# Layer 2: cross-attention and low-rank feed-forward as one stage instead of two

**Profiler page.** How to read it: one execution, slowest core, us unless ns; L and a number is a source line. 1 busy time by engine, 2 the same in 40 slices (tenths; PEclk the granted TensorE clock), 3 DMA queues, 4 the chain that set the end, 5 groups by cost and what they waited for, 6 DMA issues and landing times. The chain is left out here.

```text
span 2207.7 us, 34060 instructions
## 1 busy us (share of the span) xinstructions
PE 1956.6 (89%) x12515; PEld 1501.4 (68%) x12579; DVE 1183.6 (54%) x2356; ACT 920.2 (42%) x1881; POOL 536.6 (24%) x957
## 2 busy tenths in 40 slices
PE   5995996787688889999999899799899899999997
PEld 4663885576546656666666588656688688888897
DVE  4773223438726368888888634467534543223232
ACT  4221002323355568888888623233332332222232
POOL 0012322330024322222222333301223132221222
PEclk9997996589899999999999999899999899999999
DMA  3004552000033864433332130210000444655684
GB/s 99 1 1 138 167 151 53 28 18 2 1 34 92 230 168 96 96 80 82 82 83 71 38 95 1 32 41 1 15 1 1 159 142 146 196 175 159 186 283 162
DMA packets 169668, 198.94 MB, mean 90 GB/s; under 512 B 43627, under 2 KB 139906, under 8 KB 163360
## 3 DMA queue, kind: packets, MB, share of 16 engines
q1 hardware_dynamic: 157840, 183.67, 28.5%
q0 software_dynamic: 10944, 13.03, 3.2%
q10 hardware_dynamic: 720, 0.07, 0.0%
HBM read 162.45 MB, written 36.70 MB: 90 GB/s over the span
## 5 line engine op out<-in xcount | busy, mean ns | idle before, releaser
L3045 DVE TENSOR_REDUCE l3s_mx<-banks 128x1 f32<-128x1024 f32 x256 | 308.4, 1215 | 26.8 <-PE banks L2941 26.2
L1295 PE MATMUL banks<-l3f_xrt,l3f_w 128*128 128x256 f32 (+1 forms) x1536 | 275.5, 340 | 1.5 <-issue 1.5
L1295 PEld LDWEIGHTS banks<-l3f_xrt,l3f_w 128*128 128x128 f32 x1536 | 248.1, 191 | 26.9 <-issue 1.7
L2941 PE MATMUL banks<-l_stack 128*128 128x512 bf16 x960 | 250.1, 382 | 10.3 <-PEq L44 7.5
L1580 DVE TENSOR_SCALAR l3f_sg<-banks 128x256 f32<-128x256 f32 (+1 forms) x192 | 71.9, 374 | 280.1 <-PE banks L1295 280.1
L1362 ACT ACTIVATE l3f_sg<-l3f_sg 128x256 f32<-128x256 f32 (+1 forms) x192 | 72.3, 376 | 201.8 <-DVE l3f_sg L1580 201.8
L3036 ACT ACTIVATE x_features<-banks,l3s_mx 128x1024 f32<-128x1024 f32 x128 | 142.5, 1113 | 25.4 <-DVE l3s_mx L3045 24.4
L2941 PEld LDWEIGHTS banks<-l_stack 128*128 128x128 bf16 x1024 | 100.7, 98 | 75.8 <-issue 11.5
L3036 ACT ACTIVATE xn_tokens<-banks,l3s_mx 128x1024 f32<-128x1024 f32 x128 | 142.5, 1113 | 19.2 <-DVE l3s_mx L3045 19.1
L1308 PE MATMUL banks<-l3f_w,l3f_ht 128*128 128x256 f32 x624 | 138.5, 379 | 0.0
L2957 PE MATMUL banks<-ident,xn_tokens 128*128 128x128 f32 x832 | 120.5, 277 | 17.9 <-DVE l_shared L3008 9.9
(11 more groups left out here) (551 smaller groups left out, 3551.2 us busy)
## 6 DMA issues: line engine op xcount, KB each, us to landing
l3f_w<-in_L_ffn_gate_up_w_dram SPq DMA_DIRECT2D x24, 2048.0 KB, 8.3
l3f_w<-in_L_ffn_down_w_dram SPq DMA_DIRECT2D x24, 1024.0 KB, 7.5
l0f_w<-in_L_ffn_W_dram SPq DMA_DIRECT2D x16, 1024.0 KB, 7.4
l_stack<-l_q_part SPq DMA_DIRECT2D x64, 256.0 KB, 6.2
l_stack<-l_k_part SPq DMA_DIRECT2D x64, 256.0 KB, 12.4
l_q_part<-l_stack SPq DMA_DIRECT2D x24, 256.0 KB, 3.0
l_k_part<-l_stack SPq DMA_DIRECT2D x24, 256.0 KB, 3.7
l_values<-l_shared SPq DMA_DIRECT2D x16, 256.0 KB, 3.8
```

Source lines behind the costliest of these rows:

```text
L1295: last = nc.tensor.matmul(ps[:, f % 4, h * PAIR:h * PAIR + size(t)], w1_sb[:, p, dc, h * FF + f * P:h * FF + (f + 1) * P], xrt[:, p, dc, 0 ...
L2941: last = nc.tensor.matmul(ps[:, 2 * (v % SCORES) + h, :], stack[p][0][s][:, r, si * P:(si + 1) * P], stack[p][1][s][:, r, h * 512:(h + 1) ...
L3045: nc.vector.tensor_reduce(mx[:, v % RING:v % RING + 1], ps[:, 2 * (v % SCORES):2 * (v % SCORES) + 2, :].rearrange("p a n -> p (a n)"), AX_ ...
```

**Timings so far.**

- median time: 2205.1 us
- span of the profiled execution: 2207.7 us
- TensorE (PE) busy: 1956.6 us, 89%
- VectorE (DVE) busy: 1183.6 us, 54%
- ScalarE (ACT) busy: 920.2 us, 42%
- GpSimd (POOL) busy: 536.6 us, 24%
- first store of the low-rank stage (l2f_pr): at 612.01 us

**Reference program.**

```python
x = x + tanh(g_xattn[2]) * L2_xattn(layernorm(x), ctx, Wq, Wkv, Wo)
x = x + tanh(g_ffn[2])   * L2_ffn(layernorm(x), U1, V1, b1, U2, V2, b2)

def L2_xattn(x, z, Wq, Wkv, Wo):       # 16 heads of 16, 64 keys
    Q = (x @ Wq.T).reshape(B, xN, 16, 16)
    KV = (z @ Wkv.T).reshape(B, zN, 2, 16, 16)
    K, V = KV[:, :, 0], KV[:, :, 1]
    attn = softmax(einsum('bqhd,bkhd->bhqk', Q, K) * 16 ** -0.5)
    return einsum('bhqk,bkhd->bqhd', attn, V).reshape(B, xN, 256) @ Wo.T

def L2_ffn(x, U1, V1, b1, U2, V2, b2): # rank 64, hidden width 1024
    return (gelu(x @ U1 @ V1 + b1) @ U2) @ V2 + b2
```

**Modification.** The two stages become one block with 14 passes. The feed-forward of a pair runs behind its attention in the same loop: a pass j has the turn of the normalised tokens of pair j-3 (j-4 before), the first rank of j-3, the hidden layer of j-4 in two halves, the second rank and the output of j-5, and the second residual add and norm of j-6. Scores and hidden layer share banks 0 to 3; the first rank and the low-rank output share bank 5, and the second rank bank 4, with the turned probabilities. GELU stands between the exponentials on ScalarE. The feed-forward's weights are fetched at the start of the merged block, followed by those of layer 3, and VectorE and GpSimd wait for them at the top of their programs. The buffers of the attention's prepared weights lie at the other side of SBUF, and live until the merged stage ends. The weight loader's function `low_rank_weights` is moved and not changed.

```diff
+
+def stage_narrow_and_low_rank(core, a, prepared, plan, following, beside):
...
+    gate2 = core["gate_ffn"][:, 2:3]
+    G, R = 4, 64
+    TURN, FIRST, HIDDEN, SECOND, ADD = 3, 3, 4, 5, 6
     wq_t, wo_t, k_blk, v_blk, one_blk = prepared["made"]
...
         with nc.Block() as block:
             @block.sync
             def _(sp):
+                fetch(sp, plan)
                 fetch(sp, following)
 
             @block.gpsimd
             def _(pool):
-                for j in range(PAIRS):
-                    norm_root(pool, j)
+                def add_bias(m):
+                    pool.wait_ge(norm_stored, m + 1)
+                    for u in range(2):
+                        i = 2 * m + u
+                        last = nc.gpsimd.tensor_tensor(core["x"][:, i, :], core["x"][:, i, :], b2[:, :], ALU.add)
+                    last.then_inc(bias_added, 1)
+
+                pool.wait_ge(bias_made, 1)
+                for j in range(PAIRS + ADD):
+                    if 2 <= j <= PAIRS + 1:
+                        norm_root(pool, j - 2)
+                    if ADD <= j:
+                        low_root(pool, j - ADD)
+                        if j - ADD in (3, 4):
+                            beside["root"](pool, j - ADD - 3)
+                    if TURN <= j < PAIRS + TURN:
+                        add_bias(j - TURN)
...
                     if j >= 1:
                         pe.wait_ge(centred, 2 * j)
+                    if j >= HIDDEN + 1:
+                        pe.wait_ge(hid_stored, FC * (j - HIDDEN))
...
                 def turn(j):
+                    if j >= HIDDEN - 1:
+                        pe.wait_ge(p_stored, j - FIRST + 1)
+                    if j >= SECOND:
+                        pe.wait_ge(r_stored, j - SECOND + 1)
+                        pe.wait_ge(low_added, j - SECOND + 1)
...
-                    if j >= 3:
-                        pe.wait_ge(norm_stored, j - 2)
+                    if j >= 2:
+                        pe.wait_ge(norm_stored, j - 1)
...
+                def first_rank(m):
+                    if m == 0:
+                        pe.wait_ge(weights_in, weights_total)
+                    pe.wait_ge(norm_stored, m + 1)
+                    if m >= FIRST:
+                        pe.wait_ge(low_added, m - FIRST + 1)
+                    if m >= 1:
+                        pe.wait_ge(p_stored, m)
+                    for dc in range(DC):
+                        for s in range(2):
+                            last = nc.tensor.matmul(ps[s * R:(s + 1) * R, 5, 0:PAIR], u1[:, dc, :],
+                                                    core["xt"][:, dc, PAIR * m:PAIR * (m + 1)],
+                                                    start=(dc == 0), stop=(dc == DC - 1))
+                    last.then_inc(p_ready, 1)
+
+                def hidden(m, side):
+                    pe.wait_ge(p_stored, m + 1)
+                    pe.wait_ge(centred, 2 * min(m + HIDDEN + 1, PAIRS))
+                    for h in range(2 * side, 2 * side + 2):
+                        n = FC * m + 2 * h
+                        if n >= 4:
+                            pe.wait_ge(hid_stored, n - 2)
+                        for s in range(2):
+                            nc.tensor.matmul(ps[:, (n + s) % 4, 0:PAIR], v1[s * R:(s + 1) * R, h, :],
+                                             pr[s * R:(s + 1) * R, m % 2, :], start=True, stop=True).then_inc(hid_ready, 1)
+
+                def second_rank(m):
+                    pe.wait_ge(hid_stored, FC * (m + 1))
+                    pe.wait_ge(probs_stored, 4 * min(m + SECOND, PAIRS))
+                    if m >= 1:
+                        pe.wait_ge(r_stored, m)
+                    for f in range(FC):
+                        s = f % 2
+                        last = nc.tensor.matmul(ps[s * R:(s + 1) * R, 4, 0:PAIR], u2[:, f, :], ht[:, m % 2, f, :],
+                                                start=(f < 2), stop=(f >= FC - 2))
+                    last.then_inc(r_ready, 1)
+
+                def low_output(m):
+                    pe.wait_ge(r_stored, m + 1)
+                    pe.wait_ge(p_stored, min(m + SECOND - FIRST + 1, PAIRS))
+                    if m >= 1:
+                        pe.wait_ge(low_added, m)
+                    for u in range(2):
+                        last = nc.tensor.matmul(ps[:, 5, u * D:(u + 1) * D], qr[:, m % 2, u * P:(u + 1) * P], v2[:, :],
+                                                start=True, stop=True)
+                    last.then_inc(low_ready, 1)
...
-                for j in range(PAIRS + 4):
+                for j in range(PAIRS + ADD):
                     if j < PAIRS:
                         scores(j)
                     if j + 1 < PAIRS:
@@ -2330,13 +2431,23 @@
                         output(j - 2)
                     if 1 <= j <= PAIRS:
                         turn(j - 1)
-                    if j >= 4:
+                    if HIDDEN <= j < PAIRS + HIDDEN:
+                        hidden(j - HIDDEN, 0)
+                    if TURN <= j < PAIRS + TURN:
                         pe.wait_ge(q_stored, min(j + 2, PAIRS))
                         pe.wait_ge(sums_read, min(j - 1, PAIRS))
-                        norm_turn(pe, j - 4, tiles_of(core["xn"]))
+                        norm_turn(pe, j - TURN, tiles_of(core["xn"]))
                     if 1 <= j <= PAIRS:
                         pe.wait_ge(q_stored, min(j + 2, PAIRS))
                         values(j - 1)
+                    if HIDDEN <= j < PAIRS + HIDDEN:
+                        hidden(j - HIDDEN, 1)
+                    if FIRST <= j < PAIRS + FIRST:
+                        first_rank(j - FIRST)
+                    if SECOND <= j < PAIRS + SECOND:
+                        second_rank(j - SECOND)
+                        low_output(j - SECOND)
+                beside["turn"](pe, 0)
...
+                def gelus(m, side):
+                    if m == 0 and side == 0:
+                        act.wait_ge(weights_in, weights_total)
+                    for f in range(4 * side, 4 * side + 4):
+                        n = FC * m + f
+                        act.wait_ge(hid_ready, n + 1)
+                        if m >= 2 and f == 0:
+                            act.wait_ge(r_ready, m - 1)
+                        nc.scalar.activation(ht[:, m % 2, f, :], ps[:, n % 4, 0:PAIR], ACT.Gelu_apprx_tanh,
+                                             bias=b1[:, f:f + 1]).then_inc(hid_stored, 1)
+
+                def store_p(m):
+                    act.wait_ge(p_ready, m + 1)
+                    if m >= 2:
+                        act.wait_ge(hid_ready, FC * (m - 1))
+                    copy_bank(nc, pr[:, m % 2, :], ps[:, 5, 0:PAIR]).then_inc(p_stored, 1)
+
+                def store_r(m):
+                    act.wait_ge(r_ready, m + 1)
+                    if m >= 2:
+                        act.wait_ge(low_ready, m - 1)
+                    copy_bank(nc, qr[:, m % 2, :], ps[:, 4, 0:PAIR]).then_inc(r_stored, 1)
+
                 store_queries(0)
-                for j in range(PAIRS + 4):
+                for j in range(PAIRS + ADD):
                     if j + 1 < PAIRS:
                         if j >= 1:
                             act.wait_ge(scores_ready, j)
@@ -2363,14 +2497,31 @@
                             if j >= 3:
                                 act.wait_ge(heads_ready, 2 * (j - 2))
                             copy_bank(nc, pt[:, (j - 1) % 2, n % 4, :], ps[:, 4 + n % 2, :]).then_inc(probs_stored, 1)
-                    if j >= 4:
-                        norm_store(act, j - 4, [(core["xt"], None, None)])
                     if j < PAIRS:
                         exponentials(2 * j + 1)
+                    if HIDDEN <= j < PAIRS + HIDDEN:
+                        gelus(j - HIDDEN, 0)
+                    if TURN <= j < PAIRS + TURN:
+                        norm_store(act, j - TURN, [(core["xt"], None, None)])
+                    if HIDDEN <= j < PAIRS + HIDDEN:
+                        gelus(j - HIDDEN, 1)
+                    if FIRST <= j < PAIRS + FIRST:
+                        store_p(j - FIRST)
+                    if SECOND <= j < PAIRS + SECOND:
+                        store_r(j - SECOND)
+                beside["store"](act, 0)
             @block.vector
             def _(dve):
-                for j in range(PAIRS + 4):
+                dve.wait_ge(weights_in, weights_total)
+                nc.vector.tensor_scalar(b2[:, :], b2[:, :], gate2, None, ALU.mult).then_inc(bias_made, 1)
+                for j in range(PAIRS + ADD):
+                    if ADD <= j:
+                        m = j - ADD
+                        dve.wait_ge(low_ready, m + 1)
+                        dve.wait_ge(bias_added, m + 1)
+                        x2 = pair_of(core["x"], m)
+                        nc.vector.scalar_tensor_tensor(x2, ps[:, 5, :], gate2, x2, ALU.mult, ALU.add).then_inc(low_added, 1)
```

(104 more changed lines are left out.)

**Estimate beforehand.** TensorE's in-order program was taken as the bound: 154 us for its work, plus 9 us front, 8 us end and 4 us table loads and store wait, 175 us in place of 190. Forecast 2190 us, range 2178 to 2202.

**Outcome.** The edit hardly moved the run time (-0.43%).

The changed kernel takes 2195.5 us (median of 6 runs, 2194.07 to 2202.33), the kernel before 2206.2 us in the same runs: ratio 0.9957, interval 0.9944 to 0.9969. That is 10.7 us less.

What follows compares the result with a forecast made beforehand.

Steps and rivals of the forecast that it cites:

- The mechanism: Layer 2: VectorE-bound attention and TensorE-bound feed-forward each have room for the other; overlapped, they take 175 us, not 190.
- The step that failed: Merged loop: TensorE does its 140 us of work at the feed-forward's density, 0.91, in 154 us.
- The table loads: ScalarE, alternating Exp and GELU: about eight loads of 1.28 us; with the values' store wait, 4 of 10 us reach TensorE.
- The weights: Start of the merged block: VectorE's new wait for the feed-forward's weights costs 2 us at most, within the rounding.
- The last pair alone: End of the merged stage: the final pair's hidden layer, second rank, output and norm run without overlap, adding 8 us.
- the front: Start of the merged stage: three attention passes of about 12 us, TensorE idle for a quarter, adding 9 us.
- The missing barrier: Between attention and feed-forward: the merge takes away one drain and refill with its barrier; no separate size given.
- The other side: Merged passes: shared score banks make one serial chain, 22.6 us a pass, stage 198 us, kernel 2213 us; slower 0.06.

**Why the prediction was right on the direction and too high on the gain.**

The forecast was 2190 us, 15 us less, with 2178 to 2202 as the range; measured were 2195.5 us, 10.7 us less. Direction and range held. The mechanism held in part: the room that each stage has for the other was not used in the passes with both, and the gain came where the attention drains. That the total is only 5.5 us off is partly luck. For the stage, 35 us in which TensorE stands were forecast and 45.9 us came, while the same 1417 products, put at 140 us, took 134.5 us at a granted clock of 0.93 in place of 0.90.

**Where the gain comes from.** It comes from the passes in which the attention runs empty (the drain). Before, from 582.8 to 609.9 us, only the tail of the attention was there, and its windows and products read:

```profile
582.80:609.90 27.10, 15.08 (x115) 11.45 (x112) 12.80 (x20) 4.67 (x8) 1.98 (x4) 0.71 0.00 1
```

```profile
563.53 1.89 PE L2315 MATMUL banks<-l2a_wo_t,l2a_heads 128*128 128x256 f32 x8
...
598.86 3.78 PE L2315 MATMUL banks<-l2a_wo_t,l2a_heads 128*128 128x256 f32 x8 [3.45 <-DVE l2a_heads L2403]
```

TensorE works 15.1 of 27.1 us, waits for VectorE's scaled heads, its granted clock is 0.71 on average, and the same output product that took 1.89 us at full clock takes 3.78 us here, after 3.45 us in which TensorE stood. In the change, feed-forward passes in full work fill this stretch. Cut by passes, the kernel before has 34.0 us of start, 59.4 us for the five following passes with scores (523.4 to 582.8), 27.1 us of drain and 69.5 us of feed-forward. The change has 36.7, 96.3 and 47.4 us. It did about four pairs of feed-forward (five first ranks, four hidden layers, three second ranks) in the five passes, which before took 4 x 6.8 = 27.1 us. So the part behind the scores went from 27.1 + 69.5 - 27.1 = 69.5 to 47.4 us, 22.1 us less; the five passes went from 59.4 + 27.1 = 86.5 to 96.3 us, 9.8 us more; the start takes 2.7 us more. Sum: 9.6 us less, as measured from the first query product to layer 3's first projection (190.0 to 180.4 us). The 10.7 us between the medians hold 1.1 us more, which no run assigns.

The runs show it. With the feed-forward three passes later, so that three of these four pairs run behind the scores, the kernel took 2195.8 us and the stage 180.35 us: nothing lost. With it five passes later, so that it only starts when the attention is almost through, the kernel took 2206.0 us and the stage 190.2 us, as before the change, though the barrier between the stages was gone. Up to the last scores these two kernels took the same, 91.9 and 91.8 us (81.5 before the change); behind them the one took 88.4 and the other 98.4 us (108.5 before). So the seam alone gave 10.2 us, which the passes with scores lost again, and a feed-forward already in full work in the drain gave 10.0 us more.

**The step that failed.** The prediction took it that TensorE would work at a density of 0.91 in the merged loop, as in the feed-forward alone, with 4 us more for table loads and for the values waiting behind four GELUs. In the five passes with both halves it worked 71.0 of 96.3 us, 0.74. The wait was named rightly and sized wrongly, 4 us where it grew by 12.6: ahead of the values TensorE stands 17.0 us for the store of the normalised tokens (4.4 before), up to 3.5 us a pass, because ScalarE does that store behind the exponentials, the table load and four GELUs. With the norm's turn and store put ahead of the hidden layer's first half, and nothing else, this wait was 4.9 us, the stage 165.6 us and the kernel 2178.6 us. The place of this turn and its store, moved together, took back 14.9 us, more than the 9.6 us that the change gained. It is why a pass with both halves took 20.3 us, against 11.9 and 6.8 us for the two apart; with the store ahead the same pass took 17.9 us. The five passes then took 82.2 us, 4.3 us less than the 86.5 us for the same work before, so the overlap in them pays too once the store is out of the way.

**The table loads.** About eight were expected, seven came, of 1.28 us each. With the GELU left out (Identity in its place), and so no loads, the stage took 174.1 us in place of 180.4: 6.3 us of their 8.9 reach the stage, in one execution. The Trainium skill, ScalarE: Activation LUTs, section "What ACT_TABLE_LOAD costs", has about 1283 ns for the load, which this trace repeats, and a drain of about 1380 ns beside it, which it does not: the exponential starts at 583.34 and takes 1.06 us, the load starts at 584.41 and the GELU at 585.71. The rule of the same page, section "Table sets: the hidden batching unit", to batch calls by set, is borne out here in small: the alternation costs those 6.3 us. The place of the store is the larger cost, 14.9 us; the two overlap, since in the change the load stands ahead of the store.

**The weights.** VectorE's new wait was put at 2 us at most. By the rows of the changed kernel it waits for the last of the feed-forward's weights and then for nothing:

```profile
487.19 2.09 PE L2326 MATMUL banks<-l2a_k_blk,l2a_q 32*128 32x128 f32 x32 [0.78 <-ACT l2a_q L679]
...
491.61 0.35 DVE L2517 TENSOR_SCALAR weights<-weights,gate_ffn 128x256 f32<-128x256 f32 x1 [11.60 <-DMA weights<-in_L_ffn_V_dram]
491.88 1.21 DVE L2530 TENSOR_REDUCE l2a_mx<-banks 128x16 f32<-128x1024 f32 x1
```

The first maximum starts 4.7 us behind the start of the first scores, against 2.2 us before the change: 2.5 us more, a little over the bound, and the start of the stage is 2.7 us longer. No run took this wait away.

**The ends.** The last pair alone was put at 8 us. From its second half of the hidden layer (648.09 us) to the first product of layer 3 (663.06 us) it took 15.0 us, of which TensorE worked 8.7 us and stood 6.3 us, 5.3 of them at the barrier ahead of layer 3. As time without work this term was about right. So was the front: 9 us were added for it, and TensorE stood 10.8 of its 36.7 us. The missing barrier was counted as a gain; no run takes it apart from the overlap of drain and filling, and the two together gave the 10.2 us told above.

**The other side.** The strongest way to a slower kernel was one serial chain of scores, hidden layer and GELU through the shared banks, 22.6 us a pass and 2213 us. The full pass came near it, 20.3 us, but not by that chain: with the store ahead and the banks shared as before it took 17.9 us. Only three to four passes are full, and the drain paid for them.

**What to carry to other kernels.**

Two pipelined stages that are merged gain first where one of them drains; there the other must already be in full work, not just starting, and with fewer shared passes the merged loop here gained as much, as long as the store stood behind the GELUs. Before trusting a busy-share estimate, go through each in-order program of the merged loop and look for a short operation that another engine waits for and that now stands behind the long work of the other half: here moving it ahead took 14.9 us off the stage, and the merge without that 9.6 us.

**What was not expected of the hardware.**

The program ahead of the stage is the same in every kernel here, but for where some buffers lie, yet in the seven traces the first query product stood anywhere from 482.4 to 489.4 us. It goes with the moment at which TensorE's granted clock comes back from its lower level (1.2 GHz) to the higher (2.4 GHz). The kernel before, and the changed one, by windows:

```profile
420.00:440.00 20.00, 15.54 (x58) 12.45 (x59) 4.49 (x24) 3.69 (x8) 9.55 (x19) 0.50 0.24 74
440.00:460.00 20.00, 18.29 (x68) 13.62 (x68) 3.17 (x8) 4.80 (x13) 7.64 (x13) 0.82 0.02 7
```

```profile
420.00:440.00 20.00, 15.92 (x68) 12.56 (x68) 4.48 (x23) 5.33 (x14) 9.25 (x18) 0.60 0.24 72
440.00:460.00 20.00, 19.17 (x87) 15.80 (x88) 7.64 (x21) 4.71 (x11) 11.42 (x20) 1.00 0.02 6
```

In 440 to 460 us the granted clock was 0.82 and 0.83 in the two traces with the first query at 489.4 and 489.1 us, 0.91 at 485.7, and 1.00 in the four from 482.4 to 484.0. Both traces shown have TensorE busy throughout 432 to 436 us. In the changed kernel's the clock was full from 436 us on. In the one before it was 0.93 only from 440 to 444 us, in which TensorE worked 2.8 of 4 us, fell back to 0.50, and was full again from 452 us. So the start of the stage moved by up to 7 us with the same work ahead of it, and the kernel before ranged from 2197.9 to 2212.0 us over its runs; what sets the moment of the clock's return stays open. A change of this size is better read from one stage cut at fixed instructions.
